# First batch's score stacks loaded during the projections, 24 of its score tiles taken in the last projection step, and the near table loaded behind them

### Which function is being tuned?

```python
x = x + cross_attention(layernorm(x), ctx, Wq, Wkv, Wo, rel_bias)
    # q = xn @ Wq; k, v = split(ctx @ Wkv)
    # s = einsum('bhsd,bhkd->bhsk', q, k) + bias[bucket(k - s)]   (no scaling)
    # out = softmax(s, axis=-1) @ v @ Wo
x = x + moe(layernorm(x), gate, experts_gate_up, experts_down, shared...)
```

### Which lines change?

SyncE's loop over the projection steps is unrolled, and after each of the steps 1 to 6 it issues four of the 24 stack transfers of batch 0 (two of the six terms of one half of the heads). The near table for GpSimd, which was loaded after step 5, is now loaded behind the stores of step 7, and its wait moves from the end of the projection block to ScalarE in the attention block. In the last projection step TensorE makes the first 24 score tiles of batch 0 in two banks that only the transposes had used, between the projections and behind them, and VectorE takes their row maxima between its splits and behind them. The attention block starts at tile 24. The constant rows of the stacks are loaded there, those of the second buffer behind the first maxima; ScalarE exponentiates the near table ahead of the split of `nearb`.

```diff
--- before.py
+++ after.py
...
+            nm = held.enter_context(nc.sbuf_tensor("at_nm", [P, NS], F32))
...
@@ -226,7 +227,7 @@
 
 def project_counts(count, sem):
     return dict(
-        weights=sem("pr_weights"), near_in=sem("pr_near_in"), half=sem("pr_half"),
+        weights=sem("pr_weights"), half=sem("pr_half"),
         x_in=[count(f"pr_x_in{u}", 16) for u in range(2)], c_in=[count(f"pr_c_in{u}", 16) for u in range(2)],
         parts_out=[count(f"pr_parts_out{u}", 16) for u in range(2)], v_out=[count(f"pr_v_out{u}", 16) for u in range(2)],
         stats=count("pr_stats", 8), rstd=count("pr_rstd", 2), xn=count("pr_xn", TB),
@@ -288,22 +289,16 @@
             load_x(1, 1)
             load_c(1, 1)
             tables.store(sp)
-            with sp.Fori(0, B // 2 - 1) as it:
-                for u in range(2):
-                    step(it * 2 + u, u, False)
-
-            sp.wait_ge(tables.out, 80)
+            for n in range(B):
+                step(n, n % 2, n >= B - 2)
+                if n == 1:
+                    sp.wait_ge(c["parts_out"][0].sem, c["parts_out"][0].value(0))
+                    sp.wait_ge(tables.out, 80)
+                if 1 <= n <= 6:
+                    half, at = divmod(n - 1, 3)
+                    load_stacks(sp, sc, qs, ks, c2["stack"], 0, 0, half, range(2 * at, 2 * at + 2))
             for at_, h, width in runs(POOL_PAIRS):
-                sp.dma_start(near[:, at_:at_ + width, :], sc["diag"][h:h + width, :, P - 1:P - 1 + NEAR_W].rearrange("h k j -> k h j")).then_inc(c["near_in"], 16)
-            step(B - 2, 0, True)
-
-            sp.wait_ge(c["parts_out"][0].sem, c["parts_out"][0].value(0))
-            load_stacks(sp, sc, qs, ks, c2["stack"], 0, 0, 0)
-            step(B - 1, 1, True)
-            for u in range(2):
-                sp.dma_start(ks[ROW_MAX:KS, u, :, :], sc["krows"].rearrange("r (o s) -> r o s", o=1).to_broadcast([KS - ROW_MAX, H, S])).then_inc(c2["rows"], 16)
-                sp.dma_start(qs[ROW_FAR:KS, u, :, :], sc["far"].rearrange("p k h s -> (p k) h s")).then_inc(c2["rows"], 16)
-            sp.wait_ge(c["near_in"], 16 * len(runs(POOL_PAIRS)))
+                sp.dma_start(near[:, at_:at_ + width, :], sc["diag"][h:h + width, :, P - 1:P - 1 + NEAR_W].rearrange("h k j -> k h j")).then_inc(c2["near_in"], 16)
             for u in range(2):
                 sp.wait_ge(c["parts_out"][u].sem, c["parts_out"][u].value(B // 2 - 1))
                 sp.wait_ge(c["v_out"][u].sem, c["v_out"][u].value(B // 2 - 1))
@@ -344,6 +339,10 @@
                     v.tensor_scalar(xn[u][:, t, :], x[u][:, t, :], mv[u][:, t, 0:1], rstd[u][:, t:t + 1],
                                     ALU.subtract, ALU.mult).then_inc(c["xn"].sem, 1)
 
+            def row_max(j):
+                v.wait_ge(c2["s"].sem, c2["s"].value(0, j + 1))
+                v.reduce_max(nm[:, j:j + 1], tp[j % 2][:, :], X, negate=True).then_inc(c2["mx"].sem, 1)
+
             def split(n, u, it, last):
                 v.wait_ge(c["parts_out"][u].sem, c["parts_out"][u].value(it - 1))
                 for w in range(4 + 1):
@@ -357,6 +356,9 @@
                         v.tensor_sub(parts[u][:, w - 1, 2, :], rest[(w - 1) % 2][:, :], parts[u][:, w - 1, 1, :]).then_inc(c["part3"].sem, 1)
                     if w == 2 and not last:
                         normalise(n + 1, 1 - u)
+                    if last:
+                        row_max(2 * w)
+                        row_max(2 * w + 1)
 
             tables.less_max(v)
             stats(0, 0, 0)
@@ -373,6 +375,8 @@
                     body(it * 2 + u, u, it, False)
             body(B - 2, 0, B // 2 - 1, False)
             body(B - 1, 1, B // 2 - 1, True)
+            for j in range(2 * 5, AHEAD):
+                row_max(j)
 
         @block.scalar
         def _(s):
@@ -417,6 +421,14 @@
                         last = t_.transpose(tp[i][:, t * P:(t + 1) * P], xn[u][:, t, i * P:(i + 1) * P], ident[:, :])
                     last.then_inc(c["tp"].sem, 1)
 
+            def scores(j):
+                if j == 0:
+                    t_.wait_ge(c2["stack"][0].sem, c2["stack"][0].value(0))
+                if j >= 2:
+                    t_.wait_ge(c2["mx"].sem, c2["mx"].value(0, j - 1))
+                h_, qb = j // TB, j % TB
+                t_.matmul(tp[j % 2][:, :], qs[0:KQ, 0, h_, qb * P:(qb + 1) * P], ks[0:KQ, 0, h_, :], start=True, stop=True).then_inc(c2["s"].sem, 1)
+
             def body(n, u, it, last):
                 for w in range(4):
                     m = w % 2
@@ -430,6 +442,9 @@
                         rhs = xnT[u][:, i, :] if w < 2 else cT[u][:, i, :]
                         mm = t_.matmul(qk[w][:, :], lhsT, rhs, start=(i == 0), stop=(i == EC - 1))
                     mm.then_inc(c["mm"].sem, 1)
+                    if last:
+                        scores(2 * w)
+                        scores(2 * w + 1)
                 for k2 in range(2):
                     t_.wait_ge(c["v"].sem, c["v"].value(n - 1, k2 + 1))
                     for k in range(2):
@@ -438,6 +453,9 @@
                             mm = t_.matmul(vp[k2][:, k, :], cT[u][:, i, kb * P:(kb + 1) * P], wkv[:, i, E:2 * E],
                                            start=(i == 0), stop=(i == EC - 1))
                     mm.then_inc(c["vmm"].sem, 1)
+                    if last:
+                        scores(8 + 2 * k2)
+                        scores(9 + 2 * k2)
                 if not last:
                     transposes(n + 1, 1 - u)
 
@@ -451,13 +469,15 @@
                     body(it * 2 + u, u, it, False)
             body(B - 2, 0, B // 2 - 1, False)
             body(B - 1, 1, B // 2 - 1, True)
+            for j in range(12, AHEAD):
+                scores(j)
 
 
 
 def attend_counts(count, sem):
 
     return dict(
-        once=sem("at_once"), rows=sem("at_rows"), raw_in=sem("at_raw_in"), near=sem("at_near"), near_rest=sem("at_near_rest"),
+        once=sem("at_once"), rows=[sem(f"at_rows{u}") for u in range(2)], near_in=sem("at_near_in"), raw_in=sem("at_raw_in"), near=sem("at_near"), near_rest=sem("at_near_rest"),
         stack=[count(f"at_stack{i}", 16 * 2 * len(TERMS)) for i in range(2)], res=count("at_res", 16), x1_out=count("at_x1_out", 16),
         nm_out=[count(f"at_nm_out{i}", 16) for i in range(2)], nm_in=[count(f"at_nm_in{i}", 16) for i in range(2)],
         v_in=count("at_v_in", 16), v=count("at_v", H // 4), v_ones=sem("at_v_ones"),
@@ -472,6 +492,7 @@
 
 NH2 = NS // 2
 CATCH_UP = 4
+AHEAD = 24
 
 
 def score_tiles(k, first):
@@ -510,10 +531,17 @@
 TAIL_CHOOSE_ON, TAIL_CHOOSE, TAIL_CHOOSE_STEPS, TAIL_COUNT_LAST = {0: 4, 1: 3, 2: 2, 3: 2}, range(14, 18), 4, 18
 
 
-def load_stacks(sp, sc, qs, ks, loaded, n, odd, half):
+def load_rows(sp, sc, qs, ks, rows, u):
+
+    sp.dma_start(ks[ROW_MAX:KS, u, :, :], sc["krows"].rearrange("r (o s) -> r o s", o=1).to_broadcast([KS - ROW_MAX, H, S])).then_inc(rows[u], 16)
+    sp.dma_start(qs[ROW_FAR:KS, u, :, :], sc["far"].rearrange("p k h s -> (p k) h s")).then_inc(rows[u], 16)
+
+
+def load_stacks(sp, sc, qs, ks, loaded, n, odd, half, terms=range(len(TERMS))):
 
     heads = slice(H // 2 * half, H // 2 * (half + 1))
-    for i, (qi, ki) in enumerate(TERMS):
+    for i in terms:
+        qi, ki = TERMS[i]
         for k, dst, part in ((0, qs, qi), (1, ks, ki)):
             src = sc["parts"][bass.ds(n, 1), k, heads.start * D:heads.stop * D, part, :].rearrange("o (h d) s -> (o d) h s", d=D)
             sp.dma_start(dst[i * D:(i + 1) * D, odd, heads, :], src).then_inc(loaded[half].sem, 16)
@@ -636,11 +664,12 @@
                 sp.wait_ge(c["x1"].sem, c["x1"].value(n))
                 sp.dma_start(sc["x1"][n], x1[n % 2][:, :, :]).then_inc(c["x1_out"].sem, 16)
 
-            load_stacks(sp, sc, qs, ks, c["stack"], 0, 0, 1)
             for i, pair_ in enumerate(PE_PAIRS):
                 sp.dma_start(raw[i], sc["diag"][2 * pair_:2 * pair_ + 2, :, P - 1:P - 1 + NEAR_W].rearrange("h k j -> k h j")).then_inc(c["raw_in"], 16)
+            load_rows(sp, sc, qs, ks, c["rows"], 0)
             values_in(0)
             maxima(0, 0)
+            load_rows(sp, sc, qs, ks, c["rows"], 1)
             load_stacks(sp, sc, qs, ks, c["stack"], 1, 1, 0)
             sp.dma_start(wo[:, :, :], a["wo"].rearrange("(c p) e -> p c e", p=P)).then_inc(c["once"], 16)
             for dst_, src in ((gate, a["gateT"].rearrange("(c p) e -> p c e", p=P)), (wsh, a["shared"]), (wsd, a["shared_dn"]),
@@ -923,7 +952,7 @@
                 v.wait_ge(r["tiles"], 32)
                 v.tensor_scalar(twice[:, :, 1], seen[:, :], lane[:, 0:1], float(1 << 20), ALU.is_gt, ALU.mult).then_inc(r["end"], 1)
 
-            for j in range(NH2):
+            for j in range(AHEAD, NH2):
                 row_max(0, j)
             for j in range(NH2, NS - 4 * CATCH_UP):
                 if j == NH2 + 2:
@@ -1037,10 +1066,11 @@
                         s.wait_ge(c["near_rest"], (p - 1) * len(PE_PAIRS) + i + 1)
```

(22 more changed lines are left out.)

### What did one profiled run look like?

How to read it: one execution, slowest core, us unless ns; L and a number is a source line. 1 busy time by engine, 2 the same in 40 slices (tenths; PEclk the granted TensorE clock), 3 DMA queues, 4 the chain that set the end, 5 groups by cost and what they waited for, 6 DMA issues and landing times. The chain is left out here.

```text
span 1248.3 us, 23817 instructions
## 1 busy us (share of the span) xinstructions
PE 1127.3 (90%) x5707; PEld 661.2 (53%) x5708; DVE 798.8 (64%) x2062; ACT 595.3 (48%) x1471; POOL 656.2 (53%) x681
## 2 busy tenths in 40 slices
PE   4689579999999999999997999699999999999876
PEld 1345313344444343434443465488888888888632
DVE  4366388878889898989852444255555555555766
ACT  0245315667676767666766232244444444444300
POOL 0001013535388888888888676255555555555500
PEclk9989858999999999999999999899999999999989
DMA  6967998866577777676321873385555555555798
GB/s 151 160 236 261 268 125 128 95 87 101 87 138 161 148 146 158 134 169 134 125 103 70 340 298 119 107 317 170 169 172 163 168 165 165 174 166 168 270 360 347
DMA packets 121507, 219.21 MB, mean 176 GB/s; under 512 B 19721, under 2 KB 95200, under 8 KB 118260
## 3 DMA queue, kind: packets, MB, share of 16 engines
q1 hardware_dynamic: 97244, 157.49, 52.4%
q0 software_dynamic: 19968, 56.67, 12.6%
q10 hardware_dynamic: 4224, 4.19, 1.0%
HBM read 126.90 MB, written 95.56 MB: 178 GB/s over the span
## 5 line engine op out<-in xcount | busy, mean ns | idle before, releaser
L699 DVE TENSOR_REDUCE at_nm<-at_s 128x1 f32<-128x512 f32 x512 | 325.4, 681 | 74.7 <-PE at_s L1141 70.8
L950 ACT ACTIVATE at_pr<-at_st 128x512 f32<-128x512 f32 x512 | 283.5, 598 | 138.8 <-PE at_st L1155 115.7
L1479 POOL DMA_INDIRECT y<-ex_y,ex_wi x224 | 220.3, 983 | 182.3 <-issue 111.4
L1060 POOL TENSOR_TENSOR at_pr<-at_pr,weights 128x436 f32<-128x436 f32 (+1 forms) x192 | 214.3, 1121 | 111.7 <-ACT at_pr L950 109.4
L1572 PE MATMUL ex_up<-weights,ex_xT 128*128 x896 | 234.8, 385 | 5.2 <-issue 5.2
L1141 PE MATMUL at_s<-weights 96*128 96x512 bf16 x512 | 204.8, 405 | 30.9 <-PEq L243 14.7
L1080 POOL DMA_INDIRECT slots<-rt_rows,rt_slots x192 | 189.5, 987 | 57.6 <-issue 44.9
L1155 PE MATMUL at_st<-weights 111*128 111x512 bf16 x512 | 193.1, 385 | 1.1 <-ACT at_pr L950 0.7
L1572 PEld LDWEIGHTS ex_up<-weights,ex_xT 128*128 128x128 f32 x896 | 167.3, 191 | 40.9 <-issue 19.5
L1500 ACT ACTIVATE ex_sg<-ex_up 128x128 f32<-128x128 f32 x224 | 62.1, 277 | 209.3 <-PE ex_up L1572 209.3
L1175 PE MATMUL at_o<-at_pr,at_vt 128*32 128x512 f32 x1024 | 137.2, 608 | 10.0 <-POOL at_pr L1060 10.0
(11 more groups left out here) (175 smaller groups left out, 1252.4 us busy)
## 6 DMA issues: line engine op xcount, KB each, us to landing
ex_x<-slots SPq DMA_DIRECT2D x224, 160.0 KB, 2.3
weights<-parts SPq DMA_DIRECT2D x192, 128.0 KB
weights<-y SPq DMA_DIRECT2D x16, 1536.0 KB, 13.2
parts<-pr_parts SPq DMA_DIRECT2D x8, 1536.0 KB, 5.6
weights<-in_experts SPq DMA_DIRECT2D x8, 1536.0 KB, 22.0
slots<-rt_padrow SPq DMA_DIRECT2D x33, 160.0 KB, 2.7
pr_x<-in_x SPq DMA_DIRECT2D x8, 512.0 KB, 8.1
pr_cT<-in_ctxT SPq DMA_DIRECT2D x8, 512.0 KB, 8.2
```

What stands on the lines that cost most here:

```text
L699: v.reduce_max(nm[:, j:j + 1], sp_[j % 3][:, :], X, negate=True).then_inc(c["mx"].sem, 1)
L950: s.activation(pr[k % 4][:, j, :], st_[m % 3][:, :], ACT.Exp).then_inc(c["ex"].sem, 1)
L1060: g_.tensor_tensor(pr[k % 4][:, :, lo:hi], pr[k % 4][:, :, lo:hi], near[:, h_:h_ + 2, at:at + hi - lo], ALU.mult).then_inc(c["mul"].sem, 1)
L1479: g.indirect_dma_start(sc["y"], bass.IndirectOffsetOnAxis(ap=wi[u][:, 1:2].bitcast(U32), axis=0), y[u % YR][:, :], None, bounds_check=NY - ...
```

### How fast was the old version?

| | |
|---|---|
| median of 3 runs | 1252.83 us (1249.20 to 1254.93) |
| profiled execution, own time | 1250.36 us |
| its span | 1248.3 us |
| PE busy | 1127.3 us (90%) |
| DVE busy | 798.8 us (64%) |
| ACT busy | 595.3 us (48%) |
| POOL busy | 656.2 us (53%) |
| DMA queue q1 | 157.49 MB, 52.4% of 16 engines' span |

### What was expected?

Transfers were taken to bound the kernel where the change acts; the first chunk's inputs end at about 178 instead of 191.15 us, so 1252.8 less 13 us, some lost again, gives 1241 us, range 1234 to 1248 us.

### Faster or slower?

New time over old: 0.9916, so faster.

The changed kernel takes 1239.39 us (median of 5, 1237.22 to 1244.36) against 1250.54 us for the kernel before (median of 5, 1248.68 to 1254.93). The ratio is 0.9916, 95% interval 0.9897 to 0.9935: faster by about 10.5 us by this ratio; the two medians lie 11.2 us apart.

The account below looks back on a forecast made before the run.

Parts of the forecast that it names:

- That the gain comes from idle DMA time: Projection steps: DMA share 0.75 of 12.3 us leaves 3.1 us idle, 15 to 18 us over five or six steps.
- Stacks delay the loads of x by 1 us in each of five steps: Projection steps: 0.52 MB of stacks costs 4.9 us, a step needs 14.1 us of DMA, x comes 1 us late.
- Three microseconds for maxima between the splits of the last step: Last projection step: row maxima taken between VectorE's splits add 3 us.
- The barrier opens at 158 us as before: End of projections: barrier opens at about 158 us, unchanged; eight maxima (5 us) follow.
- The near table and its splits end at 178 us and start the first chunk: Attention start: near table near 166 us, TensorE parts near 169, exponentials and splits of 9 us end about 178, not 191.15.
- The rest of the kernel shifts along, "some of it lost again": After the first chunk: the rest moves earlier by 13 us, some lost again, from 1252.8 to 1241 us.
- forecast gain of 12 us: Whole kernel: 1252.8 us less 13, some of it lost again, gives 1241 us.
- The route to a slower kernel: Projection steps: stacks stall each by 3 us, near table late, 13 us eaten, 1255 us; chance of slower 0.04.

### Why was the prediction right in size and wrong in three of its steps?

The main cause of the outcome, 1250.54 to 1239.39 us, is that what stood on the way from the projections to the first transposed chunk was moved ahead into idle time of two kinds: 3.1 MB of stack transfers into idle DMA time during the projection steps, and 24 row maxima into idle VectorE time. One half of the stacks had been loaded behind the barrier, the other half ahead of the last stores of the projections. With the stacks early but no maxima taken ahead, the kernel took 1243.7 us, 6.5 us less than before by its ratio, and the first chunk started 9.1 us earlier. The maxima bring the other 4 us; the ratios to the kernel before, 0.9948 (0.9930 to 0.9965) without and 0.9916 (0.9897 to 0.9935) with them, make this size good to some 2 us. The version without the maxima also had the near table and the constant rows in their new places, so the 6.5 us are not shown to be the stacks' alone. With everything, the first chunk starts at 175.3 instead of 191.2 us, 15.9 us earlier, but 6 us are lost again within batch 0.

- **That the gain comes from idle DMA time** was right. The projection steps from 96 to 135 us took 12.8, 13.6 and 12.3 us instead of about 12.3 each, while the DMA share rose from 0.75 to 1.07 in the step before them (83.6 to 95.9 us), which kept its length. When six of the next batch's stack transfers were put into the hole that remained at the end of the projections (share 0.21 at 144 to 150 us), the kernel took 1233.7 us.
- **Stacks delay the loads of x by 1 us in each of five steps**: the sign was right, the term too large. The last step began at 134.73 instead of 132.73 us, 2.0 us late in all, and between 0.2 and 2.1 us late in the other four versions with early stacks. The sum had counted a share of 1.00 as full, by which 14.1 us of transfers don't fit into a step of 12.3 us; full stretches show a share up to 1.15, by which, as an estimate, they take 14.1 / 1.15 = 12.3 us.
- **Three microseconds for maxima between the splits of the last step**: right. From the step's start to its parts store it took 13.2 instead of 9.9 us.
- **The barrier opens at 158 us as before**: right within 1.3 us (159.3), but not for the reason of the kernel before, where the last stores held it. These were issued at 147.95 and 150.15 us and took some 5.5 us each, so they had landed by 156 us; VectorE's last maxima of the block ended at 159.0 us and held it. In the version without maxima taken ahead, where only the stores hold it, it opened at 151.5 us. That the number fits is luck: the work added on VectorE took up what the stores had gained.
- **The near table and its splits end at 178 us and start the first chunk**: wrong by 3 us, and on the bound. ScalarE had waited for the near table until 160.9 us, where the prediction had 166 us; it took up the parts for TensorE at 164.6 us, not 169, and was through with them at 173.3 us, not 178. The first chunk at 175.3 us waits for the chain of row maxima on VectorE, which works without a gap from 168 to 179 us. In the kernel before, too, this chain ended only 0.26 us ahead of the table parts, so earlier parts alone could not have moved the start by more than that. With the near table put back to its old place the kernel took 1239.3 us: its move brings nothing that the runs could show.
- **The rest of the kernel shifts along, "some of it lost again"**: this is the step that failed. The prediction named no cause and allowed about 1 us of 13; 6.1 us of 15.9 were lost. The change puts the constant rows of the second stack buffer (0.44 MB) in front of batch 1's first stacks. These stacks are needed some 12 us after the first chunk starts, and SyncE issues them only once the first maxima have been through HBM (171.5 us). TensorE waited 4.7 us for them, 3.8 us more than its place in the kernel before had cost, and then ran at a granted clock of 0.50 for over 5 us, which took 2.6 us more for the same 32 matmuls. With the rows behind the stacks the kernel took 1236.0 us, and the 6 us at this place were gone: 18.2 us from the first chunk to the second store of maxima, as before the change (18.5), instead of 24.6. But the lead of 6.6 us at that store was 3.9 us at the next one, after a longer wait (2.5 against 1.3 us) for the second half of the same batch's stacks, and the total gained 3.4 us.

That the forecast gain of 12 us came near the measured 10.5 us is in part luck, since two errors work against each other: the first chunk came 3 us earlier than forecast, and the loss behind it was 5 us larger. The route to a slower kernel (stacks among the loads of x costing 3 us a step) didn't show: 2.0 us in all, and the near table came early enough.

On the clock, the changed kernel's windows say that the granted clock was 0.92 over 186 to 191 us, in which TensorE stood idle for 4.7 us, and 0.50 over the 5 us behind. The Trainium skill, TensorE: Matmul & The Clock Gate, section What's actually happening, states two levels, 1.2 and 2.4 GHz, of which idleness brings the lower. The trace agrees: 0.63 us for a matmul of 512 columns behind the idle time, against 0.38 ahead of it. The split of the lost 6 us into 3.8 us of wait and 2.6 us of slower matmuls is measured between the same matmuls of both kernels (0.3 us of it were won back elsewhere); that the clock makes them slower is read from the rows, as no run held the clock apart.

### What carries over to other kernels?

Look for idle time of every resource ahead of a barrier, the DMA engines' included, and count what of the work behind it has its inputs there already. When a start moves forward, follow the queue for the next thing needed: a transfer that had been hidden by the old delay comes onto the path, and a small load put in front of it costs time again (here 0.44 MB, 3.4 us of the total). A stall of TensorE can cost more than its length where the clock falls: here 3.8 us of wait and 2.6 us behind it. And follow a saving to the end of the kernel: of 6.6 us won at one store, 3.9 us were left at the next.

### What did the runs show of the hardware?

Stack transfers of 16 partitions in pieces of about 1 KB ran at 103 to 127 GB/s with the DMA engines full (share 1.14 and 1.15), while other transfers right behind them ran at 350 GB/s and above. The Trainium skill, DMA: Bandwidth & Descriptors, section Specifications, gives 512 B as the least transfer for full rate. The trace doesn't contradict a least size, but it shows that here pieces of twice that stay at a third of the rate behind them. Whether the 16 partitions or the pieces make these transfers slow was not run, so the price of a transfer is better taken from rows of the same shape. Also, the reported mean DMA share exceeds 1 in full stretches, up to 1.15 over 10 us, so one less the share is only a rough measure of what is free.
